# Squares and mean subtraction moved to ScalarE, and quartered DMA transposes merged into one each

**Profiler page.** The page is one execution under the profiler, slowest core; times in us unless marked ns, Lnnn a source line. Parts: engine busy times, 40 slices in busy tenths (PEclk is TensorE's granted clock), DMA queues, the critical chain, the costliest instruction groups (busy, mean ns, idle before and its releaser), DMA issues.

```text
span 10959.1 us, 60063 instructions; the slowest of 8 cores (10937.2 to 10959.1 us)
## 1 busy us (share of the span) xinstructions
PE 2747.9 (25%) x10512; PEld 749.3 (7%) x10512; DVE 5743.1 (52%) x8314; ACT 3080.2 (28%) x3217; POOL 100.4 (1%) x209
## 2 busy tenths in 40 slices
PE   0000000000006652243243234334224433421112
PEld 0000000000001110011011001001001100100001
DVE  7667774777600025544534553553554455357775
ACT  0011110111107753343342335334134434410000
POOL 0000000000000000000000000000000000000000
PEclk9999999999999986677676667667667767765556
DMA  4610003000022210011011011101101101200001
GB/s 116 157 55 20 23 23 81 23 23 23 13 66 52 44 43 22 21 27 37 22 39 46 21 23 30 33 22 41 43 21 26 39 22 25 48 24 10 11 17 38
DMA packets 1009431, 402.54 MB, mean 37 GB/s; under 512 B 966064, under 2 KB 970160, under 8 KB 1000880
## 3 DMA queue, kind: packets, MB, share of 16 engines
q1 hardware_dynamic: 992816, 323.20, 13.0%
q0 software_dynamic: 16256, 75.51, 1.8%
HBM read 289.46 MB, written 75.50 MB: 33 GB/s over the span
## 4 chain that ended last, share of the span: by engine, by line
DVE 50%; ACT 18%; PE 11%; issue 11%; DMA 6%; SPq 2%; DVEq 2%; ACTq 0%; POOLq 0%; POOL 0%
ACT etAB L584 11%; DVE attnN L161 6%; DVE qb L161 5%; DVE qa L161 4%; DVE attnN L160 4%; PE ndA L600 4%; DVE qd L160 3%; PE megaAB L572 3%; PE ndB L605 2%; DVE qe L160 2%; DVEq L134 2%; DMA out_fm<-ych 2%; SPq L424 1%; DMA w1qn<-hq 1%; DVE Drec L630 1%
## 5 line engine op out<-in xcount | busy, mean ns | idle before, releaser
L584 ACT ACTIVATE etAB<-megaAB,cpool 128x1024 bf16<-128x1024 f32 x2048 | 2211.1, 1111 | 737.7 <-PE megaAB L577 708.7
L572 PE MATMUL megaAB<-qfq,kch 64*128 64x512 bf16 x2048 | 815.1, 401 | 3343.1 <-DMA kch<-Kfm 3343.1
L630 DVE RECIPROCAL Drec<-Dall 1x512 f32<-1x512 f32 x32 | 106.9, 3341 | 2664.4 <-ACT Dall L625 2664.4
L600 PE MATMUL ndA<-etAB,vsl 128*65 128x512 bf16 x2048 | 797.4, 389 | 2235.7 <-DVE qc L238 1036.7
L577 PE MATMUL megaAB<-qfq,kch 64*128 64x512 bf16 x2048 | 815.3, 401 | 0.0
L605 PE MATMUL ndB<-etAB,vsl 128*65 128x512 bf16 x2048 | 799.0, 390 | 0.0
L462 PE MATMUL ffnps<-xq,w1t 128*128 128x512 bf16 x896 | 351.2, 559 | 1620.8 <-DVE qa L214 1393.4
L161 DVE SCALAR_TENSOR_TENSOR attnN<-attnN 128x1024 f32<-128x1024 f32 x576 | 705.7, 1225 | 60.6 <-DVE attnN L160 0.9
L219 ACT ACTIVATE qb<-qa 128x512 f32<-128x512 f32 x128 | 80.6, 629 | 1923.8 <-DVE qa L214 1923.8
L161 DVE SCALAR_TENSOR_TENSOR qb<-qd,qb 128x512 f32<-128x512 f32 (+1 forms) x806 | 554.8, 688 | 86.5 <-DVE qd L160 3.2
L572 PEld LDWEIGHTS megaAB<-qfq,kch 64*128 64x128 bf16 x2048 | 188.6, 93 | 4229.6 <-issue 4229.6
(11 more groups left out here) (143 smaller groups left out, 4573.1 us busy)
## 6 DMA issues: line engine op xcount, KB each, us to landing
kch<-Kfm SPq DMA_DIRECT2D x32, 2048.0 KB, 8.4
vsl<-Xn SPq DMA_DIRECT2D x2048, 32.0 KB, 1.9
xbuf<-x_tok SPq DMA_DIRECT2D x64, 512.0 KB, 4.3
w1t<-w1qT SPq DMA_DIRECT2D x128, 256.0 KB, 3.0
w2t<-w2qT SPq DMA_DIRECT2D x32, 1024.0 KB, 8.0
Xn<-xnc POOLq DMA_DIRECT2D x64, 256.0 KB, 4.5
Kfm<-kch POOLq DMA_DIRECT2D x8, 2048.0 KB, 8.3
attnR<-w SPq DMA_DIRECT2D x16, 512.0 KB, 4.0
```

What stands on the lines that cost most here:

```text
L572: e.matmul(t["megaAB"][kpar][:, 0:SW], t["kch"][par][0:64, kt * 128:(kt + 1) * 128], t["qf"][0:64, p * SW:(p + 1) * SW], start=True, stop= ...
L584: self.op("scalar", "act", lambda e, kpar=kpar: e.activation(t["etAB"][kpar], t["megaAB"][kpar], AF.Exp, bias=cp[:, 3:4], scale=1.0))
L600: pvpar=pvpar: e.matmul(t["ndA"], t["vsl"][pvpar][:, 0:65], t["etAB"][pkpar][:, 0:SW], start=(pkt == 0), stop=(pkt == cfg.NKT - 1)))
L630: self.vop(lambda e, h0=h0: e.reciprocal(t["Drec"][h0], t["Dall"][h0]))
```

**Timings so far.**

| | us |
|---|---|
| time, median of 3 (range) | 10959.65 (10956.3 to 10961.51) |
| profiled execution: time / span of its slowest core | 10961.01 / 10959.1 |
| last normalized tile's store issued / first channel's row sum starts | 432.69 / 440.26 |
| one tile of the layer norm, period (timeline) | 6.60 |
| load of one x tile, issue to landing (median) | 4.3 |
| row sum of one channel on VectorE, subtraction on VectorE | 8.69, 2.35 |
| last channel's subtraction ends, rounding of the biases starts | 583.88 |
| rounding and transposing of w1 and w2 end, attention's first loads issued | 3278.06 |
| DMA engines' busy share: 5 to 419 us / 440 to 560 us / 1750 to 1836 us / 3000 to 3270 us | 0.42 / 0.83 / 0.71 / 0.21 |
| share of the span: VectorE, ScalarE, TensorE busy | 52%, 28%, 25% |

**Computes.**

```python
# x: (2, 8192, 1024) f32; w1: (4096, 1024); w2: (1024, 4096)
def attn(x):                                   # 16 heads of 64
    xh = x.reshape(B, T, 16, 64)
    xc = xh - mean(xh, axis=1, keepdims=True)  # mean over all T tokens
    corr = softmax(einsum('bthd,bThd->bhtT', xc, xc))
    return einsum('bhtT,bThd->bthd', corr, xh).reshape(B, T, D)

def ffn(x, w1, b1, w2, b2):                    # q(v, e, m): round to a small float
    h = q(einsum('bsd,hd->bsh', q(x,4,3), q(w1,4,3)) + q(b1,4,3), 5, 10)
    y = q(einsum('bsh,dh->bsd', q(relu(h),4,3), q(w2,4,3)) + q(b2,4,3), 5, 10)
    return where(keep, y / 0.8, 0)             # fixed dropout mask

x = x + attn(layernorm(x))
x = x + ffn(layernorm(x), w1, b1, w2, b2)
```

**Patch.** x squared in the layer norm goes from VectorE to ScalarE (Square), beside the row sum of x, and the row sum of the squares waits for it. The subtraction of a channel's mean goes from VectorE to ScalarE (Identity with the negated mean as bias); the next channel's row sum waits for it, since it writes the same `s1`. Each block that was transposed by four DMAs of a quarter of the rows is transposed by one DMA; for Xn it waits for all normalized tiles, where each quarter had waited for its own.

```diff
             self.wait("vector", f"l_xb{par}", ldv)
-            self.vop(lambda e: e.tensor_tensor(t["sq1"], xbuf, xbuf, ALU.mult))
+            self.wait("scalar", f"l_xb{par}", ldv)
+            self.wait("scalar", "dve", self.cnt["dve"])
+            self.op("scalar", "act", lambda e: e.activation(
+                t["sq1"], xbuf, AF.Square, bias=0.0, scale=1.0))
+            sq_act = self.cnt["act"]
             self.vop(lambda e: e.reduce_sum(t["s1"], xbuf,
                                             axis=mybir.AxisListType.X))
+            self.wait("vector", "act", sq_act)
             self.vop(lambda e: e.reduce_sum(t["s2"], t["sq1"],
                                             axis=mybir.AxisListType.X))
...
         for ch in range(cfg.NCH):
             par = ch % 2
+            self.wait("sync", "s_vt0", p0_vt[0])
+            self.wait("sync", "s_vt1", p0_vt[1])
             self.wait("sync", f"s_kc{par}", self.kb_done[par])
-            for c in range(4):
-                self.wait("sync", "s_vt0", self.vt_q[c][0])
-                self.wait("sync", "s_vt1", self.vt_q[c][1])
-                if self.on("sync"):
-                    self.eng.dma_start_transpose(
-                        t["kch"][par][:, c * TQ:(c + 1) * TQ],
-                        t["Xn"][c * TQ:(c + 1) * TQ, ch * 128:(ch + 1) * 128]
-                    ).then_inc(self.sems[f"l_kc{par}"], 16)
-                self.bump(f"l_kc{par}", 16)
-            ldv = self.cnt[f"l_kc{par}"]
+            if self.on("sync"):
+                self.eng.dma_start_transpose(
+                    t["kch"][par], t["Xn"][:, ch * 128:(ch + 1) * 128]
+                ).then_inc(self.sems[f"l_kc{par}"], 16)
+            ldv = self.bump(f"l_kc{par}", 16)
             self.wait("vector", f"l_kc{par}", ldv)
+            self.wait("vector", "act", self.s1_act)
             self.vop(lambda e, par=par: e.reduce_sum(
                 t["s1"], t["kch"][par], axis=mybir.AxisListType.X))
             self.vop(lambda e: e.tensor_scalar(
-                t["s1"], t["s1"], 1.0 / float(cfg.T), None, ALU.mult))
-            self.vop(lambda e, par=par: e.tensor_scalar(
-                t["kch"][par], t["kch"][par], t["s1"][:, 0:1], None, ALU.subtract))
-            kcd = self.cnt["dve"]
-            self.wait("gpsimd", "dve", kcd)
+                t["s1"], t["s1"], -1.0 / float(cfg.T), None, ALU.mult))
+            kdv = self.cnt["dve"]
+            self.wait("scalar", f"l_kc{par}", ldv)
+            self.wait("scalar", "dve", kdv)
+            self.op("scalar", "act", lambda e, par=par: e.activation(
+                t["kch"][par], t["kch"][par], AF.Identity,
+                bias=t["s1"][:, 0:1], scale=1.0))
+            kca = self.cnt["act"]
+            self.s1_act = kca
+            self.wait("gpsimd", "act", kca)
...
             for ch in range(ncols // 128):
                 self.wait("sync", "s_tr0", nat_done)
                 self.wait("sync", "s_tr1", self.tr_store[1])
-                for c in range(4):
-                    if self.on("sync"):
-                        self.eng.dma_start_transpose(
-                            stage[:, c * NRQ:(c + 1) * NRQ],
-                            nat[c * NRQ:(c + 1) * NRQ,
-                                ch * 128:(ch + 1) * 128]
-                        ).then_inc(self.sems[stage_sem], 16)
-                    self.bump(stage_sem, 16)
-                sld = self.cnt[stage_sem]
+                if self.on("sync"):
+                    self.eng.dma_start_transpose(
+                        stage[:, 0:nrow_tiles * 128],
+                        nat[:, ch * 128:(ch + 1) * 128]
+                    ).then_inc(self.sems[stage_sem], 16)
+                sld = self.bump(stage_sem, 16)
```

More of the change, by code:

```diff
@@ L91, in __init__ @@
         self.vt_store = [0, 0]
-        self.vt_q = [(0, 0)] * 4
+        self.s1_act = 0
         self.xb_done = [0, 0]
@@ L351, in emit @@
                 t["xnc"][par], sem=f"s_vt{par}")
-            if (tt + 1) % max(1, cfg.NTT // 4) == 0:
-                self.vt_q[(tt + 1) // max(1, cfg.NTT // 4) - 1] = (
-                    self.cnt["s_vt0"], self.cnt["s_vt1"])
         p0_vt = [self.cnt["s_vt0"], self.cnt["s_vt1"]]
-        TQ = cfg.T // 4
         for ch in range(cfg.NCH):
             par = ch % 2
+            self.wait("sync", "s_vt0", p0_vt[0])
+            self.wait("sync", "s_vt1", p0_vt[1])
             self.wait("sync", f"s_kc{par}", self.kb_done[par])
-            for c in range(4):
-                self.wait("sync", "s_vt0", self.vt_q[c][0])
-                self.wait("sync", "s_vt1", self.vt_q[c][1])
-                if self.on("sync"):
-                    self.eng.dma_start_transpose(
-                        t["kch"][par][:, c * TQ:(c + 1) * TQ],
-                        t["Xn"][c * TQ:(c + 1) * TQ, ch * 128:(ch + 1) * 128]
-                    ).then_inc(self.sems[f"l_kc{par}"], 16)
-                self.bump(f"l_kc{par}", 16)
-            ldv = self.cnt[f"l_kc{par}"]
+            if self.on("sync"):
[3 more added lines that the diff above has]
+            ldv = self.bump(f"l_kc{par}", 16)
             self.wait("vector", f"l_kc{par}", ldv)
+            self.wait("vector", "act", self.s1_act)
             self.vop(lambda e, par=par: e.reduce_sum(
@@ L417, in w_prep @@
             nat_done = self.cnt["s_tr0"]
-            NRQ = nrow_tiles * 128 // 4
             for ch in range(ncols // 128):
```

**Outcome.** New time over old: 0.9842, so faster.

| | us |
|---|---|
| before, median of 8 (range) | 10959.47 (10956.3 to 10961.52) |
| after, median of 8 (range) | 10786.18 (10779.14 to 10793.25) |
| ratio, 95% interval | 0.9842 (0.9831 to 0.9853) |

A forecast was written before the change was run, and what follows sets the result against it. The changed stages run one after another ahead of attention, so savings move the end one for one: 10960 - 83 + 30 - 80 = about 10827 us, attention and FFN untouched. Predicted 10828 us, range 10785 to 10890.

The forecast's parts named there:

- The square: Layer norm: Square on ScalarE fits under the first row sum, removing about 1.3 us per tile, 64 times: -83 us.
- The blocks of w2: Transposing w2: one piece of 1024 rows takes about 3.7 us against 6.2 us, 32 times: -80 us.
- The blocks of w1: Transposing w1: four pieces take 7.9 us and seem limited by data, so one piece changes 0, give or take 8.
- The centring: Centring after layer norm: one-piece transposes 17 to 21 us, slower subtraction, lost head start; last subtraction some 30 us later.
- the lost early start of the first channel: Start of centring: the first channel loses the head start of three quarters of its transpose, 12 to 15 us.
- The subtraction's size: Centring: the subtraction rises from 2.35 us on VectorE to about 8 us on ScalarE.
- The strongest way to a slower end: Xn and w1: single long transposes at half rate would cost 224 us, giving about 11050 us; chance of slower 0.04.

**Why the kernel became 173 us faster, and where the prediction was right.**

The main cause: transposing a block of weights by one DMA in place of four, and squaring x on ScalarE in place of VectorE. With the weights' transposes put back into quarters alone the kernel took 10885.5 us, 99 us above the changed 10786.2; with the square put back alone it took 10853.6 us, 67 us above. (The kernel before took 10953.4 us beside these two and 10959.5 us beside the changed kernel; through the ratios to it the differences are 105 and 73 us.) The centring of K, that is the subtraction of each channel's mean with the transposes of Xn ahead of it, became 8.5 us longer.

**The square, forecast -83 us: right, in mechanism and size.** VectorE sets the period of a tile, and ScalarE's Square (1.06 us) hides under the row sum of x (1.22 us). The period fell from 6.60 to 5.33 us and the stage by 82.8 us (mean of the cores); with the square put back the stage took 432.3 us again. The loads, 4.7 us to landing, still fit.

**The blocks of w2, forecast -80 us: right in mechanism, a little small.** One staging buffer makes issue, landing and store of a block follow one another, and DMA activity was low (share 0.21), so three of four issues of 1.10 to 1.24 us stood on the path. I took 3.7 us for one piece of 1024 rows, from a piece that had three others ahead of it; alone it lands in 3.1 us (median). The stage fell by 93.5 us. With two pieces per block in place of one the stage took 218.4 us, between 195.6 us for one piece and 288.6 us for four: the second piece costs 0.7 us per block and the next two 2.2 us together, since every piece but the last adds a whole issue while the last one's landing hardly shrinks (2.7 us for 512 rows, 2.4 us for 256). The Trainium skill, in "DMA: Bandwidth & Descriptors", section "Rules for kernel authors", says to coalesce many small transfers into one and that under 64 KB one pays mostly overhead. The trace agrees that merging pays: the quarters here were pieces of just 64 KB (256 x 128 bf16), and a piece of four times the size landed only 0.7 us later.

**The blocks of w1, forecast 0, give or take 8: too small.** I held the 7.9 us of four pieces of 1024 rows to be limited by data. One piece of 4096 rows lands in about 6.4 us, and the stretch of w1's transposing and w2's rounding fell by 14.3 us; with the quarters put back alone it rose again by 9.4 us.

**The centring, forecast +30 us: the step that failed.** It became 8.5 us longer on average (157.7 against 149.2 us, 148 to 172 us over the cores). The channels go in pairs, one for each of two buffers. The starts of the row sums split the stage, here for the four ways to combine pieces of Xn and engine, mean of the cores in us:

| transposes of Xn, subtraction | last store to first row sum | first to seventh row sum: three pairs | seventh row sum to rounding: last pair | sum |
|---|---|---|---|---|
| quarters, VectorE (kernel before) | 8.1 | 117.9 | 23.2 | 149.2 |
| one piece, ScalarE (kernel after) | 16.0 | 108.7 | 33.0 | 157.7 |
| one piece, VectorE | 15.7 | 118.2 | 23.8 | 157.7 |
| quarters, ScalarE | 9.1 | 128.1 | 33.6 | 170.8 |

I had forecast 12 to 15 us for the lost early start of the first channel; it cost 7.9. The subtraction's size was nearly right: 7.1 us on ScalarE against 2.35 us on VectorE, where I had 8. (The Trainium skill, "ScalarE: Activation LUTs", section "Rules for kernel authors", advises VectorE for add and multiply, up to about three times faster per element in bf16. The trace agrees for this operation: 7.1 to 2.35 us is a factor of 3.0.) In the last pair it counts twice and in full, 9.8 us. What failed is the three pairs before: I laid a transpose of fixed length, 17 to 21 us taken from the kernel before, end to end with a row sum, a slower subtraction and a store, so that they came out longer. They became 9.2 us shorter.

What the traces show in its place: a transpose has no fixed length, and the time it takes goes with whether the other buffer's store runs beside it. In the changed kernel, of the 48 transposes from the third on (all cores), 41 overlap a store by at most 2.2 us between issue and landing and land in 9.6 to 13.5 us, median 10.2; the 7 others overlap one by 7.2 to 8.3 us and land in 16.0 to 17.2 us. A store that meets no transpose takes 6.8 us (median). Store and transpose together thus need about as long as the 16.3 us of a channel's row sum and subtraction, and they mostly take turns: most pairs take 33 to 35 us, of which two row sums and two subtractions, one after another, are 32.5. On cores 6 and 7 they do not, and every pair takes 40 to 41 us; those cores hold most of the spread of the stage.

With the subtraction alone put back on VectorE, the stores leave only 11.6 us apart. Now 25 of 48 transposes have a store beside them (for more than 1 us) and land in 19.3 us (median), the pairs lose what the subtraction gained, and the total stayed at 10784.8 us. With Xn back in quarters alone, a channel that met no store still took 13.5 us from its first issue to its last landing (median), too long to take turns within 16.3 us; half the channels met a store and took 18.1 us, and the total rose to 10804.1 us. With the row sum and the subtraction both left out, transposes and stores lie on each other throughout, each transpose from the third on takes 19 to 30 us, and the time from the first transpose to the eighth was 136 us, against 127.5 us in the changed kernel.

**One part of this stays open.** The overlaps are read from the traces; no run held stores and transposes apart on purpose, so that the shorter pairs come from their taking turns is argued from these durations. Why single cores fall out of step is not known. The same code gave a centring of 157.7, 154.2, 153.6 and 153.9 us in four kernels, and the first of these is the one with two such cores.

**The sum.** I forecast -133 us and a time of 10828 us; -173 us came. By the stages, on the mean of the cores, it is -176 us; of the 43 us between, 21.5 lie in the centring, 14.3 in w1 and 13.5 in w2, less 4.0 us by which attention and the FFN were longer and 1.9 us in the rounding of w1. These three errors all had the same sign, and my range, 10785 to 10890 us, had little room on that side: the measured 10786.2 us lies 1.2 us inside it, and four of the eight runs lie below 10785. That the median fell inside is luck. The strongest way to a slower end that I had named, long transposes at half rate, did not come: a piece of 8192 rows took 13.1 to 17.2 us on the slowest core, and as little as 9.6 us on others.

**What to carry to other kernels.**

Where one buffer is filled by several DMAs and then drained, price the issues ahead of the last one, not the data: at a DMA share of 0.2, three issues per block were worth 93 us here. Before a transfer is put into a sum as a fixed duration, look at the DMA share of its stretch and at what runs beside it; at 0.8 here transposes lengthened as soon as other work was taken away, and a faster subtraction changed nothing in the total. Elementwise work of an engine that sets a stage's period can be given to an idle one when it fits under an instruction that is needed anyway, as 1.06 us of squaring did here under 1.22 us of row sum.

**What the runs showed of the hardware.**

- One transpose of 8192 x 128 bf16 landed after 9.6 to 17.2 us in the changed kernel and after 10.4 to 29.9 us with the row sums and subtractions left out, depending on what else the DMA engines carried; with stores pressed against transposes they moved 206 GB/s at a share of 1.11, with pauses between 225 GB/s at 0.82 (core 5 of the two kernels).
- A store of 8192 x 128 bf16 (the first six of each core) took 6.5 to 8.2 us where a transpose ran beside it for at most 1 us and up to 9.7 us beside one in the changed kernel, and 14.3 to 23.5 us with the row sums and subtractions left out, where transposes ran beside every store.
- SyncE's issue of a transpose took about 1.1 to 1.25 us for 256 rows and 1.15 us for 1024 in the transposing of w2, so the first three quarters of a block cost as much issue time as three whole blocks.
